# Attention output projection split by channel halves over units 0 to 2, with the second norm and the feed-forward steps moved one unit earlier

### What is the reference?

```python
mod = (silu(c) @ wmod).reshape(2, 6, 1, 256)
sa, ca, ga, sb, cb, gb = mod[:, 0], ..., mod[:, 5]
h = layernorm(x) * (1 + ca) + sa
x = x + ga * attention(h, wq, wk, wv, wo)      # softmax(q k / 4) v, then @ wo.T
h = layernorm(x) * (1 + cb) + sb
gate, up = split(h @ ternary(w_gate_up).T)
hid = silu(gate) * up
x = x + gb * (rms_norm(hid) @ ternary(w_proj).T)
```

### What was edited?

The output projection of 512 tokens was issued as two token halves, in units 2 and 3, each over both halves of the 256 attention channels. Now the first 128 channels (quads 0 and 1, turned well before) are multiplied in unit 0 for the first token half and in unit 1 for the second, and the other 128 channels of both token halves are added in unit 2. The second norm moves from unit 6 to 5, the turning of its result from units 7 and 8 to 6 and 7, the first feed-forward step from unit 10 to 9 and the last from 28 to 27; unit 28 has the last `project` (it was in 30), and the sums of squares and the finishing steps of VectorE move up too. Unit 10 stays in `AT_NEW_QUAD`, and its step is now the second one. The number of matrix products is the same.

```diff
-        AT_ATTN3, AT_WO, AT_LN2, AT_H2 = 1, (2, 3), 6, (7, 8)
+        AT_ATTN3, AT_WO, AT_LN2, AT_H2 = 1, 2, 5, (6, 7)
...
-        AT_FFN = (10, 11, 12, 13, 14, 15, 16, 18, 19, 21, 22, 23, 24, 26, 27, 28)
+        AT_FFN = (9, 10, 11, 12, 13, 14, 15, 16, 18, 19, 21, 22, 23, 24, 26, 27)
         AT_NEW_QUAD = (10, 18, 26)
-        AT_TOGETHER = (3, 8, 11, 12, 13, 14, 15, 16, 19, 22, 23, 24, 27, 28)
-        AT_LEAVE = 20
-        AT_RMS = (22, 30)
-        AT_FINISH = (26, 27, 28)
-        AT_LAST_PJ = 30
+        AT_TOGETHER = (7, 11, 12, 13, 14, 15, 16, 19, 22, 23, 24, 27)
+        AT_LEAVE = 19
+        AT_RMS = (20, 29)
+        AT_FINISH = (21, 23, 25)
+        AT_LAST_PJ = 28
+        AT_LAST_FINISH = 30
...
-            def project_attn(i, n):
-                pe.wait_ge(attn_turned, i * KC)
-                if n == 0:
+            def project_attn(i, n, c):
+
+                if c == 0 and n == 0:
                     misc_start(misc_at(i, M_WO))
+                if c:
+                    pe.wait_ge(attn_turned, i * KC)
                 bank, made = ((misc_ps[:], misc_made), (flat_gu, lent_made))[n]
                 b = (i - 1) // 2
                 for t in range(2):
                     tok = slice((2 * n + t) * P, (2 * n + t + 1) * P)
-                    for c in range(KC):
-                        rhs = wo_g[:, b, c, :]
-                        ins = mm(bank[:, t * D:(t + 1) * D], attn_t[:, c, tok], rhs, start=(c == 0), stop=(c == KC - 1))
-                ins.then_inc(made, 1)
+                    ins = mm(bank[:, t * D:(t + 1) * D], attn_t[:, c, tok], wo_g[:, b, c, :], start=(c == 0 and t == 0),
+                             stop=(c == KC - 1), skip_group_check=True)
+                if c:
+                    ins.then_inc(made, 1)
...
                     if ffn and u in AT_FFN:
                         s = AT_FFN.index(u)
                         gate_up(i, s)
-                        project(i, s - 1)
+                        if s:
+                            project(i, s - 1)
                     if ffn:
-                        if u in AT_WO:
-                            project_attn(i, AT_WO.index(u))
+                        if u < HALVES:
+                            project_attn(i, u, 0)
+                        if u == AT_WO:
+                            for n in range(HALVES):
+                                project_attn(i, n, 1)
...
-                    if u in AT_ATTN and u < AT_FFN[0]:
+                    if u in AT_ATTN and u <= AT_FFN[0]:
                         take_quad(i, AT_ATTN.index(u))
                     if ffn:
                         if u == AT_ATTN3:
                             take_quad(i - 1, QUADS - 1)
-                        if u in AT_WO:
-                            add_attn(i, AT_WO.index(u))
+                        if u == AT_WO:
+                            for n in range(HALVES):
+                                add_attn(i, n)
...
-                    if u in AT_ATTN and u >= AT_FFN[0]:
+                    if u in AT_ATTN and u > AT_FFN[0]:
                         take_quad(i, AT_ATTN.index(u))
                     if ffn:
                         if u in AT_FINISH:
                             finish(i, 0, AT_FINISH.index(u))
                         if u == AT_RMS[1]:
                             leave_pj(i, 1)
-                        if u == UNITS - 1 and i < BLOCKS - 1:
+                        if u == AT_LAST_FINISH and i < BLOCKS - 1:
                             for stage in range(3):
                                 finish(i, 1, stage)
```

### What does the profiler show before the change?

How to read it: one execution, slowest core, us unless ns; L and a number is a source line. 1 busy time by engine, 2 the same in 40 slices (tenths; PEclk the granted TensorE clock), 3 DMA queues, 4 the chain that set the end, 5 groups by cost and what they waited for, 6 DMA issues and landing times.

```text
span 417.0 us, 7338 instructions
## 1 busy us (share of the span) xinstructions
PE 390.8 (94%) x2744; PEld 169.5 (41%) x2744; DVE 288.0 (69%) x689; ACT 304.6 (73%) x378; POOL 99.3 (24%) x136
## 2 busy tenths in 40 slices
PE   7999979989999999999999999999999999998964
PEld 6665512113323344343323444433334444364543
DVE  4977978994346567667666676685576766968764
ACT  2546479989997988878879788888888888813430
POOL 3043000000000044243100443441004333400870
PEclk9999979989999999999999999999999999999996
DMA  8944862000000202020300000002000000000001
GB/s 252 356 155 145 254 180 93 0 20 10 10 21 0 59 0 59 2 57 2 108 0 20 2 20 2 19 2 72 0 2 0 2 0 2 2 25 27 1 2 53
DMA packets 17800, 21.23 MB, mean 51 GB/s; under 512 B 2017, under 2 KB 15073, under 8 KB 17761
## 3 DMA queue, kind: packets, MB, share of 16 engines
q1 hardware_dynamic: 16480, 18.62, 14.8%
q0 software_dynamic: 480, 1.57, 1.1%
q10 hardware_dynamic: 800, 0.53, 0.4%
HBM read 13.90 MB, written 6.82 MB: 50 GB/s over the span
## 4 chain that ended last, share of the span: by engine, by line
PE 72%; DVE 10%; ACT 7%; POOL 4%; issue 3%; DMA 1%; SPq 0%; DVEq 0%; POOLq 0%; ACTq 0%
PE pv L922 24%; PE scores L909 13%; PE ffn L962 11%; ACT probs L720 7%; PE ffn L976 6%; PE scores L833 3%; POOL probs L652 2%; PE ffn L853 2%; PE pv L833 2%; POOL probs L651 2%; DMA w_gu_t<-in_L_attn_wv_dram 1%; PE misc L939 1%; PE ffn L939 1%; PE ffn L909 1%; DVE pv_squares L1499 1%
## 5 line engine op out<-in xcount | busy, mean ns | idle before, releaser
L720 ACT ACTIVATE probs<-scores 128x1024 f32<-128x1024 f32 x235 | 229.0, 1033 | 35.7 <-PE scores L909 35.2
L922 PE MATMUL pv<-probs,v_all 128*32 128x512 f32 x1024 | 139.3, 616 | 2.6 <-DVE pv_squares L1499 2.4
L909 PE MATMUL scores<-q_wide_op,k_wide_op 48*128 48x512 f16 x470 | 82.4, 388 | 6.7 <-ACT probs L720 4.6
L909 PEld LDWEIGHTS scores<-q_wide_op,k_wide_op 48*128 48x128 f16 x470 | 19.7, 93 | 94.1 <-ACT probs L720 64.8
L1540 DVE SCALAR_TENSOR_TENSOR w_neg<-w_pos,ffn 128x256 f32<-128x256 f32 x48 | 20.2, 422 | 45.7 <-ACT w_pos L724 45.5
L962 PE MATMUL ffn<-w_stage,w_gu_t 128*128 128x256 f16 x384 | 50.2, 274 | 1.4 <-DVE w_stage L1265 0.8
L962 PEld LDWEIGHTS ffn<-w_stage,w_gu_t 128*128 128x128 bf16 x384 | 33.7, 97 | 38.0 <-issue 33.0
L624 POOL TENSOR_TENSOR w_neg<-w_pos 128x256 f32<-128x256 f32 x42 | 27.4, 653 | 85.1 <-DVE w_pos L1543 85.1
L621 POOL TENSOR_TENSOR w_neg<-w_pos 128x256 f32<-128x256 f32 x6 | 4.0, 668 | 163.8 <-DVE w_pos L1543 111.1
L922 PEld LDWEIGHTS pv<-probs,v_all 128*32 128x32 f32 x1024 | 20.4, 108 | 43.2 <-issue 36.4
L1265 DVE TENSOR_TENSOR w_neg<-w_pos,w_neg 128x256 f16<-128x256 f32 x48 | 34.4, 717 | 1.6
(11 more groups left out here) (229 smaller groups left out, 448.4 us busy)
## 6 DMA issues: line engine op xcount, KB each, us to landing
q_wide_op<-q_scratch SPq DMA_DIRECT2D x32, 96.0 KB, 2.3
k_wide_op<-k_scratch SPq DMA_DIRECT2D x16, 192.0 KB, 3.7
x_sb<-_attn_hidden_states_dram SPq DMA_DIRECT2D x4, 512.0 KB, 8.5
w_stage<-in_L_ffn_w_gate_up_dram SPq DMA_DIRECT2D x2, 1024.0 KB, 13.8
q_scratch<-probs SPq DMA_DIRECT2D x8, 256.0 KB, 2.8
out_dram<-w_stage POOLq DMA_DIRECT2D x6, 256.0 KB, 2.7
w_bf<-in_L_wmod_dram SPq DMA_DIRECT2D x1, 1024.0 KB, 9.2
q_scratch<-probs SPq DMA_DIRECT2D x8, 128.0 KB, 3.2
```

The costliest lines, as they stand in the source:

```text
L720: nc.scalar.activation(probs[:, u % RING, p], scores_bank(i, u, p)[:], ACT.Exp).then_inc(probs_made, 1)
L909: ins = mm(scores_bank(i, u, p)[:, e, :], k_op[rows, 2 * g + p, kt * P:(kt + 1) * P], q_op[rows, i % 2, 2 * g + p, :], start=True, stop=True)
L922: ins = mm(pv_ps[32 * h:32 * h + 32, :], v_all[:, i // 2, g, kt, h // 2, :], probs[:, u % RING, h // 2, h % 2, :], start=(kt == 0), stop=( ...
```

### How fast was the old version?

| what | before |
|---|---|
| median of 3 runs (lowest to highest) | 418.97 us (418.88 to 419.26) |
| the profiled execution: its time / span of its trace | 418.71 us / 417.0 us |
| mean granted TensorE clock | 0.977 of full speed |
| TensorE busy | 390.8 us (94%) |
| ScalarE busy | 304.6 us (73%) |
| VectorE busy | 288.0 us (69%) |
| GpSimd busy | 99.3 us (24%) |
| chain that ended last | TensorE 72%, VectorE 10%, ScalarE 7%, GpSimd 4%, issue 3% |
| exponentials on ScalarE (L720, from scores tiles) | 235 of 1033 ns mean |

### What was expected?

The prediction took TensorE to bound the kernel where the change acts. Per block it summed 1.4 - 0.27, about 1.1 us, with the projection a draw; over three blocks +3.4 us gave 422.4 us, range 419.6 to 424.6 us.

### What happened to the run time?

New time over old: 1.0217, so slower.

The kernel after takes 427.87 us in the median (425.10 to 431.22, 6 runs); the kernel before, run beside it, 418.93 us (416.79 to 419.26, 6 runs). The ratio is 1.0217, with a 95% interval of 1.0179 to 1.0256. The change makes the kernel slower by 8.94 us; the prediction was 422.4 us, at most 424.6 us.

The account below looks back on a forecast made before the run.

Parts of the forecast that it names:

- The wait in unit 10: Unit 10, second step's products: TensorE idles at least 1.1 us, about 1.4 us if unit 9's second exponential delays the tanh.
- The first step's wait: First feed-forward step, now in unit 9: its 0.27 us wait for the normed input should go.
- The projection and the end of the feed-forward: Units 0 to 2 and 28 to 31: a draw, idle time (0.37 and 0.16 us in units 1, 2) moving to the latter.
- that danger: Unit 28: the feed-forward's last projection comes nearer to its split; no size given.
- only idle times could change: TensorE, where the change acts: matrix products stay the same, so only its idle times of a few tenths of a microsecond can change.

### Why was the prediction right in its direction and wrong in its size?

**Main cause.** The change moves feed-forward pieces so close behind the pieces that feed them that TensorE waits for VectorE in three new places per block (1.57, 0.54 and 0.41 us). A block takes 84.92 us instead of 82.33 at full clock, 2.59 us more and 7.8 us over three blocks, of the 8.94 us measured. TensorE's clock falls behind the longest of these waits in some blocks, at 1.57 us each; this is the likely source of the rest, which no run measured apart. Two runs show that the waits are the cause: with the order in unit 10 mended the block took 83.64 us (422.69 us in all), and with the last projection and the tenth step moved back by a unit as well 82.26 us (418.65 us, against 418.87 us for the kernel before beside it).

The 2.59 us, by what each run changed, one step upon the other:

| part | us per block | from periods |
|---|---|---|
| output projection by channel halves, alone | -0.72 | 81.61 - 82.33 |
| all else that moved earlier, with the three waits mended, over the halves alone | +0.65 | 82.26 - 81.61 |
| last projection (with its sums and finish) and tenth step too close | +1.38 | 83.64 - 82.26 |
| second step right behind the first in unit 10 | +1.28 | 84.92 - 83.64 |

**The wait in unit 10: right.** The prediction said that the second step's products would wait at least 1.1 and about 1.4 us for VectorE to read the single gate and up area, and counted that in full. The trace shows 1.57 us, and the order mended brings back 1.28 us per block; a wait of 0.25 us stays. With such a close succession made in the kernel before, the wait was 1.38 us; that edit brought a second wait of 1.12 us and took away the first step's of 0.27 us, and the block grew by the sum, 2.22 us.

**The first step's wait: right.** The wait of 0.27 us for the normed input was said to go, and it is gone in each block.

**The projection and the end of the feed-forward: wrong.** The prediction called them a draw: the filled idle time of units 0 to 2 would move into the light units 28 to 31. The projection by channel halves, put alone into the kernel before, is in fact a gain of 0.72 us per block (415.86 us in all, against 419.37 us beside it). The moved pieces then take more than that back. The last projection, now in unit 28, waits 0.54 us for its split; the prediction named that danger and gave it no time. The projection of unit 19 waits 0.41 us until VectorE has emptied the output bank of the first half; it was not in the sum at all. With the light units in a row TensorE also waits 0.55 us for ScalarE just ahead of unit 0. Moving the last projection and the tenth step back was worth 1.38 us per block, more than the wait in unit 10. What of the earlier pieces brings the 0.65 us that stays (the norm, the first steps, or the new choice of units in which both score tiles are issued together) was not taken apart. The traces show only that TensorE's idle time is 0.19 us of it (1.32 us per block against 1.13 us with the halves alone). The other 0.46 us the profile counts as busy time, mostly that of the score tiles (22.9 against 22.3 us), though the prediction held that only idle times could change. Whether short waits lie hidden in that busy time is open.

**The clock: left out.** The prediction counted an idle time by its length alone. Behind the wait of 1.57 us the granted clock fell to a mean of 0.65 of full speed over 4.9 us in block 2 of the profile, the lower level of 1.2 GHz instead of 2.4 GHz for most of it, and `weigh` took 1.93 us instead of 1.06. The block then took 86.49 us instead of 84.92. In two profiles this happened behind three of six such waits. The Trainium skill's page "TensorE: Matmul & The Clock Gate" says, under "What's actually happening", that TensorE's clock is throttled by default and that activity releases the throttle. The trace agrees in that full clock came back after these 4.9 us, in which TensorE did not idle. The same section of the Trainium skill says that the window in which activity is watched runs freely and does not start anew with the kernel. That could explain why the same wait of 1.57 us costs nothing more in one block and 1.57 us more in another; no run here tests it. With the wait filled by products that do nothing, no fall followed in three blocks, though that kernel was slower (431.36 us), as the filler outlasts the wait. Nor did a fall follow in the three blocks of the kernel before with the close succession, with its waits of 1.12 and 1.38 us. With so few blocks the connection is likely, not proven.

**The size.** The prediction added, per block, 1.4 us for unit 10, -0.27 us for the first step and nothing for the projection and the end of the feed-forward: 1.1 us, or 3.4 us in all. Unit 10 measured 1.28 us and all the rest, the -0.27 us in it, 1.31 us. So what was put at nothing cost 1.31 + 0.27 = 1.58 us per block, or 4.7 us in three. That term is the main miss. The falls of the clock come on top: 8.94 - 7.8 leaves about 1 us in the median for them and for differences outside the three blocks.

### What carries over to other kernels?

When a piece is moved earlier in an engine's list, look at every piece around it that shares a buffer or feeds it: the distance to its producer in that engine's own order, not the unit number, decides whether it waits. TensorE had next to no idle time here, and its waits went nearly one for one into the time: 1.32 us less of waiting in unit 10 shortened a block by 1.28 us. So the end of a moved chain has to be summed like its beginning. An exception in the order of one unit (here the new quad's) should be looked at again when another piece comes to stand in it.

### What did the runs show of the hardware?

- A wait of 1.57 us on TensorE can, it seems, cost as much again behind it: three of six were followed by about 5 us at a mean granted clock of 0.65 to 0.66, at about 1.57 us each.
- The granted clock of the head, long before the changed code, differs between executions of the same instructions: a mean of 1.00 from 10.4 to 20.8 us in the profile before and 0.67 in that after. The profile after came 1.89 us later to the end of that common part. Two profiled executions of the kernel after, 427.71 and 431.22 us, differ by 1.46 us up to the first output projection and by 1.51 us in the third block, where only the slower one has a fall of the clock.
- Twelve 128-column fp32 products of the identity with itself took 2.94 us on TensorE, and the trace has 24 rows for them: two rows to a product, of about 0.12 us each.
